# Attention scores from two float32r parts on two row tiles, in place of three bf16 parts, with the shift row set by DMA

### Which function is being tuned?

```python
def proj_h(w):
    hh = w.reshape(B, T, h, dh)
    sp = jnp.clip(hh[..., 1:], -5.0, 5.0)
    x0 = jnp.sqrt(1.0 + jnp.sum(sp ** 2, axis=-1, keepdims=True) + EPS)
    return jnp.transpose(jnp.concatenate([x0, sp], axis=-1), (0, 2, 1, 3))
q, k = proj_h(v @ Wq.T), proj_h(v @ Wk.T)
vv = jnp.transpose((v @ Wv.T).reshape(B, T, h, dh), (0, 2, 1, 3))
sc = (-jnp.einsum('bhqi,bhki->bhqk', q[..., :1], k[..., :1])
      + jnp.einsum('bhqc,bhkc->bhqk', q[..., 1:], k[..., 1:])) / dh ** 0.5
at = jax.nn.softmax(sc, axis=-1)
out = jnp.einsum('bhqk,bhkc->bhqc', at, vv)
...
x = x + _layernorm(_L0_attn_ref(_layernorm(x), Wq, Wk, Wv, Wo))
x = x + _layernorm(_L0_ffn_ref(_layernorm(x), W_r, W_k, W_v, mu_r, mu_k))
```

### Which lines change?

Queries and keys are kept as two float32r parts: ScalarE's copy rounds to the first, GpSimd's subtraction writes the second, and VectorE's two operations on them go. A head's products of parts take 4 x 16 rows; the last of these 64 rows would be dimension 15 of the product of the two second parts, which is left out, and it holds ones in the keys and the shift in the queries. The 64 rows are loaded twice, on partitions 0 to 63 and 64 to 127: the keys whole in both, the queries half in each. The two matmuls of `scores` then use the two halves of the rows, which are two row tiles. The group sums are made in float32 on all 128 partitions by three additions, and their product uses the first 32 of 64 rows, with blocks in turn from the two halves. The shift goes from VectorE's row to the queries by four small transfers that SyncE issues. The buffer ring of the exponentials has three places in place of four, and two feed-forward weights are loaded after the first stage, to make room.

```diff
-PARTS = 3
-PAIRS = ((0, 0), (0, 1), (0, 2), (1, 0), (1, 1), (2, 0))
-ROWS = len(PAIRS) * DH
+PARTS = 2
+HALF = P // 2
+SUM_ROWS = 2 * DH
+SHIFT_AT = HALF - 1
+RING = 3
-LOADS = PARTS
+LOADS = 6
+BLOCK_ORDER = [(a * 2 + f) * CB + j for a in range(2) for j in range(CB) for f in range(2)]
...
-        q_two, k_two = sb("q_two", [P, 2, T], BF16), sb("k_two", [P, 2, T], BF16)
+        q_two, k_two = sb("q_two", [P, 2, 2 * CT], F32R), sb("k_two", [P, 2, T], F32R)
...
             def load_head(b, h, buf):
-                runs = [(p, PARTS - p, PAIRS.index((p, 0)) * DH) for p in range(PARTS)]
-                for p, n, row in runs:
-                    sp.dma_start(kT[buf][row:row + n * DH, :], ...
-                for p, n, row in runs:
-                    sp.dma_start(qT[buf][row:row + n * DH, :], ...
+                for f in range(2):
+                    for row, part, n, dims in ((0, 0, 2, DH), (2 * DH, 0, 1, DH), (3 * DH, 1, 1, DH - 1)):
+                        at = f * HALF + row
+                        sp.dma_start(kT[buf][at:at + n * dims, :].bitcast(F32),
+                                     k_parts[part:part + n, b, 0:dims, bass.ds(h, 1), :]
+                                     .rearrange("s i h t -> s i (h t)")).then_inc(s_k[buf], 16)
+                for f in range(2):
+                    for row, part, n, dims in ((0, 0, 2, DH), (2 * DH, 1, 1, DH), (3 * DH, 1, 1, DH - 1)):
+                        at = f * HALF + row
+                        sp.dma_start(qT[buf][at:at + n * dims, :].bitcast(F32),
+                                     q_parts[part:part + 1, b, 0:dims, bass.ds(h, 1), f * 2 * CT:(f + 1) * 2 * CT]
+                                     .rearrange("s i h t -> s i (h t)").broadcast_to([n, dims, 2 * CT])
+                                     ).then_inc(s_q[buf], 16)
+
+            def set_shift(g, buf):
+                sp.wait_ge(s_shrow, g + 1)
+                for half in range(2):
+                    for f in range(2):
+                        at, j0 = f * HALF + SHIFT_AT, (half * 2 + f) * CB
+                        sp.dma_start(qT[buf][at:at + 1, half * CT:(half + 1) * CT].bitcast(F32)
+                                     .rearrange("r (j q) -> r j q", j=CB),
+                                     shift_row[j0:j0 + CB, :]).then_inc(s_shift[half], 16)
...
             with sp.Fori(1, H // 3) as i:
                 for n in range(3):
                     refill(i * 3 + n, 0, n)
+                    set_shift(i * 3 + (n - 1), (n - 1) % 3)
...
-            nc.gpsimd.memset(k_two[ROWS:ROWS + KB, :, :], 1.0).then_inc(s_memset, 1)
+            for f in range(2):
+                nc.gpsimd.memset(k_two[f * HALF + HALF // 2:(f + 1) * HALF, :, :].bitcast(F32), 1.0).then_inc(s_memset, 1)
...
-                    nc.gpsimd.tensor_tensor(rest[0:SR, t, :], clipped[0:SR, t, :], parts[0:SR, t, 0, :],
-                                            ALU.subtract).then_inc(s_rest, 1)
+                    nc.gpsimd.tensor_tensor(parts[0:SR, t, 1, :], clipped[0:SR, t, :],
+                                            parts[0:SR, t, 0, :].bitcast(F32), ALU.subtract).then_inc(s_p1, 1)
...
-            def later_parts(c, t):
-                dve.wait_ge(s_rest, c * 4 + t + 1)
-                nc.vector.tensor_copy(parts[0:SR, t, 1, :], rest[0:SR, t, :]).then_inc(s_p1, 1)
-                dve.wait_ge(s_p1, c * 4 + t + 1)
-                nc.vector.tensor_tensor(parts[0:SR, t, 2, :], rest[0:SR, t, :], parts[0:SR, t, 1, :],
-                                        ALU.subtract).then_inc(s_p2, 1)
...
             def sum_groups(g, m, loaded):
                 dve.wait_ge(s_k[m % 3], loaded)
-                for n in range(2):
-                    last = nc.vector.tensor_tensor(half_sums[:, n, :], kT[m % 3][0:ROWS, 2 * n * NG:(2 * n + 1) * NG],
-                                                   kT[m % 3][0:ROWS, (2 * n + 1) * NG:(2 * n + 2) * NG], ALU.add)
-                ...
+                quarter = [kT[m % 3][:, n * NG:(n + 1) * NG].bitcast(F32) for n in range(GROUP)]
+                nc.vector.tensor_tensor(half_sums, quarter[0], quarter[1], ALU.add).then_inc(s_half, 1)
+                dve.wait_ge(s_half, g * 2 + 1)
+                nc.vector.tensor_tensor(half_sums, half_sums, quarter[2], ALU.add).then_inc(s_half, 1)
+                dve.wait_ge(s_half, g * 2 + 2)
+                nc.vector.tensor_tensor(group_sums[:, :], half_sums, quarter[3], ALU.add).then_inc(s_gsum, 1)
...
-            def set_shift(g, m, bank):
+            def shift_rows(g, m, bank):
                 dve.wait_ge(s_shT, g + 1)
+                for half in range(2):
+                    after(dve, s_shift[half], g * 32)
                 nc.vector.tensor_scalar(shift_row[:, :], ps[0:KB, bank, 0:P], -1.0 / GROUP, -SHIFT * DH ** 0.5,
                                         ALU.mult, ALU.add).then_inc(s_shrow, 1)
-                dve.wait_ge(s_shrow, g + 1)
-                for half in range(2):
-                    js = slice(half * KB // 2, (half + 1) * KB // 2)
-                    nc.vector.tensor_tensor(qT[m % 3][ROWS:ROWS + KB, :].rearrange("r (j q) -> r j q", j=KB)[:, js, :],
-                                            shift_row[:, :].unsqueeze(1).broadcast_to([KB, KB // 2, P]),
-                                            diag_sb[:, js].unsqueeze(2).broadcast_to([KB, KB // 2, P]),
-                                            ALU.mult).then_inc(s_shift, 1)
...
-                nc.tensor.matmul(ps[:, bank, :], qT[m % 3][0:ROWS, j * P:(j + 1) * P], group_sums[:, m % 2, :],
+                rows = slice(f * HALF, f * HALF + SUM_ROWS)
+                nc.tensor.matmul(ps[:, bank, :], qT[m % 3][rows, q0:q0 + P], group_sums[rows, :],
                                  start=True, stop=True).then_inc(s_gps, 1)
...
             def scores(g, m, kb, half):
                 if kb == 0:
-                    pe.wait_ge(s_shift, g * 2 + (half + 1))
+                    pe.wait_ge(s_shift[half], g * 32 + 32)
                 after(pe, s_exp, g * (2 * KB) + (kb * 2 + half - 1))
                 for n in range(2):
-                    q0 = (half * 2 + n) * CT
-                    last = nc.tensor.matmul(ps[:, half * 2 + n, :], kT[m % 3][0:ROWS + KB, kb * P:(kb + 1) * P],
-                                            qT[m % 3][0:ROWS + KB, q0:q0 + CT], start=True, stop=True)
+                    rows = slice(n * HALF, (n + 1) * HALF)
+                    last = nc.tensor.matmul(ps[:, half * 2 + n, :], kT[m % 3][rows, kb * P:(kb + 1) * P],
+                                            qT[m % 3][rows, half * CT:(half + 1) * CT], start=True, stop=True)
                 last.then_inc(s_scores, 1)
```

More of the change, by code:

```diff
@@ L30 @@
 F32 = mybir.dt.float32
-BF16 = mybir.dt.bfloat16
+F32R = mybir.dt.float32r
 ACT = mybir.ActivationFunctionType
@@ L80, in sem @@
             return ctx.enter_context(nc.semaphore(name))
-        q_parts = nc.dram_tensor("q_parts", (PARTS, B, DH, H, T), BF16, kind="Internal").ap()
-        k_parts = nc.dram_tensor("k_parts", (PARTS, B, DH, H, T), BF16, kind="Internal").ap()
-        w_sb = {n: sb(f"w_{n}", [P, KT, 2 * SR if n in "qk" else D]) for n in ("q", "k", "v", "o", "r", "kf", "vf")}
+        q_parts = nc.dram_tensor("q_parts", (PARTS, B, DH, H, T), F32, kind="Internal").ap()
+        k_parts = nc.dram_tensor("k_parts", (PARTS, B, DH, H, T), F32, kind="Internal").ap()
+        w_room = {n: sb(f"w_{n}", [P, KT, D]) for n in ("q", "k", "v", "o", "vf")}
+        w_sb = {"q": w_room["q"][:, :, 0:2 * SR], "k": w_room["k"][:, :, 0:2 * SR], "v": w_room["v"], "o": w_room["o"],
+                "r": w_room["q"], "kf": w_room["k"], "vf": w_room["vf"]}
         ident_sb = sb("ident_sb", [P, P])
@@ L106, in sandwich @@
         o_heads = y_sb[:, :, :].rearrange("p a b -> p (a b)").rearrange(by_head, g=HEADS, k=KB)
-        work = sb("work", [P, 4 * T])
-        clipped, rest = (work[:, n * T:(n + 1) * T].rearrange("p (t n) -> p t n", t=4) for n in range(2))
-        root, dim0 = (work[0:2 * VW, (4 + n) * T // 2:(5 + n) * T // 2].rearrange("p (b n) -> p b n", b=2)
+        work = sb("work", [P, RING * T + 16])
+        clipped = work[:, 0:T].rearrange("p (t n) -> p t n", t=4)
+        root, dim0 = (work[0:2 * VW, (2 + n) * T // 2:(3 + n) * T // 2].rearrange("p (b n) -> p b n", b=2)
                       for n in range(2))
-        parts0 = work[0:2 * VW, 3 * T:3 * T + PARTS * CT].bitcast(BF16).rearrange("p (b s n) -> p b s n", b=2, s=PARTS)
-        probs = work[:, :].rearrange("p (n q) -> p n q", n=4)
+        parts0 = work[0:2 * VW, 2 * T:3 * T].bitcast(F32R).rearrange("p (b s n) -> p b s n", b=2, s=PARTS)
+        probs = work[:, 0:RING * T].rearrange("p (n q) -> p n q", n=RING)
         xT = work[:, 0:2 * KT * (CT + 1)].rearrange("p (b k t) -> p b k t", b=2, k=KT)
@@ L122, in sandwich @@
         unread = sb("unread", [P, 2, D])
-        parts = sb("parts", [P, 4, PARTS, CT], BF16)
+        parts = sb("parts", [P, 4, PARTS, CT], F32R)
```

(74 more changed lines are left out.)

66 lines of the change are left out of this document (21 added, 45 removed).

### What does the profiler show before the change?

One profiled execution on the slowest core, in us unless ns is written; L12 is line 12 of the kernel. 1 busy time (PEld: TensorE's weight loads), 2 busy tenths in 40 slices (PEclk: granted clock), 3 DMA queues, 4 the chain that ended last, 5 costly groups with the idle time before them and its releaser, 6 DMA issues.

```text
span 1552.1 us, 23791 instructions
## 1 busy us (share of the span) xinstructions
PE 1417.7 (91%) x7776; PEld 464.6 (30%) x7776; DVE 808.3 (52%) x1538; ACT 1174.6 (76%) x1390; POOL 121.2 (8%) x136
## 2 busy tenths in 40 slices
PE   2885879999999999999999999999999999987885
PEld 1442312222222222222222222222222222435564
DVE  5885844444434444434444434444444444468988
ACT  3463378888878888878888878888888888666473
POOL 1232300000000000000000000000000001112103
PEclk9988989999999999999999999999999999998998
DMA  4333310000000000000000000000000000000003
GB/s 158 79 82 103 79 45 21 22 22 29 27 26 19 25 23 21 21 22 22 21 21 22 21 22 21 21 23 29 27 21 24 23 21 1 1 1 1 1 1 108
DMA packets 31492, 49.41 MB, mean 32 GB/s; under 512 B 2856, under 2 KB 25256, under 8 KB 31400
## 3 DMA queue, kind: packets, MB, share of 16 engines
q1 hardware_dynamic: 31399, 48.05, 10.2%
HBM read 31.26 MB, written 16.78 MB: 31 GB/s over the span
## 4 chain that ended last, share of the span: by engine, by line
PE 78%; DVE 12%; issue 4%; ACT 3%; DMA 1%; POOL 1%; SPq 1%; DVEq 0%; ACTq 0%; POOLq 0%
PE ps L1242 33%; PE ps L1231 33%; PE ps L1184 7%; DVE stats L650 2%; PE ps L1140 2%; PE ps L1147 2%; DVE work L1033 1%; DVE v_sb L994 1%; DVE y_sb L994 1%; PE ps L1250 1%; DMA k_parts<-parts 1%; DVE parts L759 1%; DVE y_sb L694 1%; DVE parts L761 1%; ACT work L531 1%
## 5 line engine op out<-in xcount | busy, mean ns | idle before, releaser
L531 ACT ACTIVATE work<-ps 128x1024 f32<-128x1024 f32 x1024 | 996.8, 1021 | 193.4 <-PE ps L1231 187.4
L792 DVE TENSOR_REDUCE group_max<-ps 128x1 f32<-128x512 f32 x512 | 344.9, 689 | 482.6 <-PE ps L1184 481.7
L1242 PE MATMUL ps<-work,v_head 128*32 128x512 f32 x4096 | 550.8, 610 | 0.4 <-ACT work L531 0.4
L1231 PE MATMUL ps<-q_two,k_two 112*128 112x512 bf16 x1408 | 426.1, 386 | 18.8 <-issue 12.7
L1231 PEld LDWEIGHTS ps<-q_two,k_two 112*128 112x128 bf16 x1408 | 105.1, 98 | 410.7 <-ACT work L531 329.6
L1231 PE MATMUL ps<-parts 112*128 112x512 bf16 x640 | 191.7, 382 | 0.6
L1242 PEld LDWEIGHTS ps<-work,v_head 128*32 128x32 f32 x4096 | 80.9, 108 | 220.7 <-issue 216.0
L1184 PE MATMUL ps<-group_sums,q_two 96*128 96x512 bf16 x352 | 124.4, 382 | 18.8 <-DMA q_two<-q_parts 8.4
L310 POOL TENSOR_TENSOR v_head<-v_sb,one_col 128x256 f32<-128x256 f32 x32 | 19.8, 619 | 1081.7 <-PE ps L1242 1081.7
L1231 PEld LDWEIGHTS ps<-parts 112*128 112x128 bf16 x640 | 47.5, 97 | 176.3 <-ACT work L531 149.9
L439 ACT ACTIVATE square<-work 120x512 f32<-120x512 f32 x32 | 20.1, 628 | 74.7 <-DVE work L754 74.6
(11 more groups left out here) (151 smaller groups left out, 994.3 us busy)
## 6 DMA issues: line engine op xcount, KB each, us to landing
q_parts<-parts SPq DMA_DIRECT2D x16, 360.0 KB, 3.0
k_parts<-parts SPq DMA_DIRECT2D x16, 360.0 KB, 3.1
k_two<-k_parts SPq DMA_DIRECT2D x22, 192.0 KB
q_two<-q_parts SPq DMA_DIRECT2D x22, 192.0 KB
x_sb<-in_x SPq DMA_DIRECT2D x8, 512.0 KB, 7.7
out<-y_sb SPq DMA_DIRECT2D x8, 512.0 KB, 3.0
k_two<-k_parts SPq DMA_DIRECT2D x22, 128.0 KB
q_two<-q_parts SPq DMA_DIRECT2D x22, 128.0 KB
```

The lines of the kernel that those rows point to most:

```text
L531: nc.scalar.activation(probs[:, kb % 4, half * 2 * CT:(half + 1) * 2 * CT].rearrange("p (a q) -> p a q", a=2), ps[:, half * 2:half * 2 + 2 ...
L792: nc.vector.tensor_reduce(group_max[:, m % 2, j:j + 1], ps[:, bank, :], AX_X, ALU.max).then_inc(s_gmax, 1)
L1231: last = nc.tensor.matmul(ps[:, half * 2 + n, :], kT[m % 3][0:ROWS + KB, kb * P:(kb + 1) * P], qT[m % 3][0:ROWS + KB, q0:q0 + CT], start=T ...
L1242: last = nc.tensor.matmul(ps[c * VW:(c + 1) * VW, 6 + m % 2, :], v_head[:, m % 2, kb, :], probs[:, kb % 4, c * CT:(c + 1) * CT], start=(kb ...
```

### How fast was the old version?

| | us |
|---|---|
| time, median of 3 (1550.77 to 1554.75) | 1552.13 |
| span of the profiled execution | 1552.1 |
| TensorE busy | 1417.7 (91%) |
| ScalarE busy | 1174.6 (76%) |
| of that, the exponentials (x1024) | 996.8, with 193.4 idle just before them |
| VectorE busy | 808.3 (52%) |
| GpSimd busy | 121.2 (8%) |
| share of TensorE in the chain that ended last | 78%, VectorE 12%, ScalarE 3% |

### Faster or slower?

Slower: a run takes 2.3% more time than it did.

The change makes the kernel slower: 1587.63 us (median of four runs, 1579.36 to 1598.90) against 1551.45 us, a ratio of 1.0231 with a 95% interval of 1.0175 to 1.0287; that it is slower is clear of the noise, whether by as much as 2% is not. The profiled execution took 1580.03 us, with a span of 1578.2 us and a mean granted clock of 0.964. The four runs lie in two pairs, near 1580 us at a granted clock of 0.964 and near 1597 us at 0.952.

A forecast was written before the change was run, and what follows sets the result against it. The prediction took ScalarE's exponentials to become the limit of attention, which fills most of the span. From 1552 us it took 113 us for 32 heads and 12 us for the front, giving about 1427 us, range 1398 to 1490.

The forecast's parts named there:

- the two score products of a pair run side by side on two row tiles: Scores: the pair's two products were taken to overlap, as the weighted sum's four column tiles do (eight records in 1.07 us).
- a float32r product runs at the pace of bf16: Score products: float32r pace assumed equal to bf16, though no profile row showed a float32r product.
- each pair of score products gives back 0.2 us: Key block: two pairs each give back about 0.2 us, more than ScalarE's 0.25 us of idle time.
- ScalarE becomes the limit at 32.2 us a head: Attention heads: four exponentials take 4.02 us unhindered, so a head falls from 36.75 to 32.2 us.
- each head would save 4.5 us before the shift: Attention heads: 36.75 to 32.2 us, 4.5 us a head, before 1 us of stall.
- The 36.75 us taken for a head: Attention before the change: time between successive heads' maxima, taken as (1188.0 - 600.0) / 16.
- the 3.5 that the prediction was left with after the shift: Attention: net saving of 3.5 us a head after the stall, times 32 heads 113 us.
- The stall by the four transfers: Shift row to queries: four SyncE transfers, about 0.66 us each to issue, estimated to stall 1 us a head.
- The 12 us that the front stage was to save: Front stage: VectorE's second and third parts go, estimated at 12 us of the path.
- larger loads down as costing little: Front stage: larger memsets and loads were said to cost little; no size given.
- products at the pace of float32 (2030 us): Score pairs: about 1.07 us instead of 0.60, adding 480 us; strongest way to slower, all slower outcomes given 0.12.
- row tiles that don't overlap (1540 us): Score pairs: if the row tiles merely don't overlap, time stays near 1540 us; no separate chance given.

### Why was the prediction wrong?

The prediction was 1427 us, faster; the kernel took 1587.63 us, slower than the 1551.45 us of the kernel before.

The main cause is the switch of tile shape that the change puts around every group product, the small product of queries and group sums from which the next head's shift is made. In the change the score products stand on 64 rows and the group products between them on 32; before, they stood on 112 and 96. At a switch the weight load of the next product is not done under the product before. That load takes 0.18 us for a float32r operand, so each of the three product steps of a key block (scores, group product, scores) costs 0.43 us (0.18 of load, 0.24 of stream). With the 1.0 us step of the weighted sum a block takes 2.28 us, where it took 2.19 us before and where ScalarE's two exponentials need about 1.0 us each. Thirteen of a head's sixteen blocks have a group product. With the group products on 48 rows and nothing else changed, their loads and those of the scores behind them went back under the streams, a steady head fell from 36.5 to 33.2 us, and the kernel took 1472.04 us: so the switches cost 115.6 us by the medians (108.7 us between the two profiled spans), more than the 79.4 us by which that kernel beats the one before. Put into the kernel before, in bf16, by cutting its group products from 96 to 64 rows, the same switch raised a head from 35.9 to 38.56 us and the time to 1638.77 us.

In these runs products of 112 and 96 rows behave as one shape, and so do products of 64 and 48; 64 and 32, and 112 and 64, behave as different ones. The weighted sum, on column tiles, is a further shape: the scores behind it begin with their load in the open in both kernels (592.80 us before, 602.77 us in the change), so that switch is no part of the difference but for the longer load.

The Trainium skill, TensorEngine Tiling (Array Packing), section Tiling Modes, says that a change of tiling mode, not of the tile alone, drains TensorE. These traces agree: 0.24 to 0.25 us of idle time on the loads around each group product of the change, and loads of the next product under the one before where the shape stays. The Trainium skill's page TensorE: Matmul & The Clock Gate, Part 3 (Packing small matmuls), says in its list of what overlaps that loads run under products in flight only where the row groups differ, though further up it also allows for a background weight buffer. The rule of the row groups does not hold in the kernel before: the load for 96 rows started 0.22 us ahead of its own product, under a product of 112 rows on the same row groups, so the measurement decides.

Point by point:

- That the two score products of a pair run side by side on two row tiles was right: a pair takes 0.50 us, as one product alone does.
- That a float32r product runs at the pace of bf16, so that each pair of score products gives back 0.2 us and ScalarE becomes the limit at 32.2 us a head, is the step that failed; a head took 36.5 us. The stream does run at that pace, about 0.24 us a product. The weight load does not: 0.18 us against 0.09 in bf16 on the same tiles. The prediction counted neither a load nor a switch. With the whole change in bf16, switches and all, a step was 0.32 us, the block fitted ScalarE's pace, a head took 32.0 to 32.6 us, and the kernel 1408.97 us (28 us of the gain lies ahead of the heads, where the transfers have half the bytes). So the switch alone would have been affordable here, and the longer load alone too (the kernel with 48 rows); together they were not.
- That each head would save 4.5 us before the shift was mis-sized as well. The 36.75 us taken for a head was a mean that holds the turn of a program loop in every sixth head; a steady head took 35.9 us. Even with the switches gone the saving was 2.7 us a head (35.9 to 33.2), not the 3.5 that the prediction was left with after the shift.
- The stall by the four transfers that bring a head's shift to its queries, put at 1 us a head, is about 0.2 us: with two transfers in place of four nearly all of the waiting went and a steady head fell from 36.5 to 36.3 us. Most of the wait lies under exponentials that ScalarE still had to do: in the change, TensorE waits 0.63 us until 612.48 us, inside six exponentials without a gap (607.94 to 614.04 us).
- The 12 us that the front stage was to save, by work that VectorE no longer does, were won and given back. TensorE was 14 us ahead (115.8 against 129.8 us) until it had to wait 18.82 us for the queries of the first head, against 8.38 us before, and it came out of that wait at 1.2 GHz; at the first shift row the change is 2.0 us behind. The prediction had put larger loads down as costing little. With parts of half the bytes the wait was 5.42 us and the first shift row 28 us earlier.
- The rivals that were named, products at the pace of float32 (2030 us) and row tiles that don't overlap (1540 us), did not happen. The one that did was not named.

Not settled: why some runs of the change take 1597 us. In the kernel with two shift transfers, a profile with a clock of 0.943 shows TensorE at 1.2 GHz after an idle 3.44 us at a turn of the program loop; that the longer runs of the change have such turns is likely, and not shown.

### What carries over to other kernels?

Before products are put on row tiles, list the shape (rows and columns of the tile) of every product that runs between them: a small product of another shape brought its own weight load and the next one's into the open, and here that cost 3.3 us in a head of 36.5. Rows were cheap to add where the tile had them: 48 rows in place of 32 saved 7%. And take the length of a stage from a steady repeat, not from a mean that holds the turns of the program loop.

### What did the runs show of the hardware?

- A weight load of 128 columns takes 0.18 us in float32r and 0.09 us in bf16, on the same 64 rows. Between the products of a key block it lengthened the step where the tile shape changed, and not where it stayed: the step from one pair of scores to the next was 0.23 us, and 0.43 us into and out of a product of 32 rows.
- Fewer rows can cost time: a bf16 group product of 64 rows among products of 112 rows made a key block 0.2 us longer (2.19 to 2.39 us) than one of 96 rows.
- Two float32r products on different row tiles can start within 0.01 us of each other also when they belong to different steps (612.69 and 612.70 us, a group product of 48 rows and the next scores).
